# Two halves of the max banks added to the ring of PSUM banks for exp scores, in the last ten steps of attention

## The chip, the cores and the metric

One Trainium2 chip, one of its cores. The metric is the device time of one execution in microseconds (us); lower is better. The engines are named as in the profile: PE is TensorE (PEld its weight loads), DVE VectorE, ACT ScalarE, POOL GpSimd, and SP the engine whose queue issues most DMAs.

## The reference, cut to what matters

Two sequences of 1024 tokens of width 128 pass through four residual layers: attention, a top-1 mixture of experts, a state-space layer and the experts again. Only the attention is touched here:

```python
x = x + attention(layernorm(x))          # 16 heads of width 8, rotary q and k
x = x + experts(layernorm(x))
x = x + state_space(layernorm(x))
x = x + experts(layernorm(x))

scores = einsum('bqhd,bkhd->bhqk', q, k) / sqrt(8)
attn = softmax(scores, axis=-1)
out = einsum('bhqk,bkhd->bqhd', attn, xv)
```

## The kernel before, in words

Each engine runs a program of its own, written out by hand; the engines are ordered by semaphores alone. There are 32 units (a sequence and a head), handled two at a time as 16 pairs. For each pair the kernel first finds the row maxima of the scores (queries on the partitions) and then computes the scores a second time, transposed (keys on the partitions), with the maxima subtracted by two extra rows of the contraction, so that `Exp` can be taken straight out of PSUM.

**The maxima.** A "fill" is two matmuls of 512 columns (`max_scores`, L1344), one for each unit of the pair, into one half of `mbank`, a PSUM tile of two halves of 1024 columns: four banks, `bank[0]` to `bank[3]`. DVE reduces one such half in one instruction (`maximum`, L765). 256 fills are done in all (`FILLS`), and they run ahead of the exponentials by 22 fills (`LEAD`). When a pair's fills are done, DVE and POOL put the maxima together (L776, L612, L615), PE transposes them (`rows_transposed`, L1355) into a bank of the exp ring, ACT copies them out (`rows_out`, L1133), and SP sends them by two DMAs into rows of `qs` (L503); the pair's first score waits for these.

**The exponentials.** The main loop of PE has 128 steps (`ATT_STEPS`), 8 for each pair, one for each block of 128 keys. In a step PE makes four scores (`scores`, L1367), each 128 keys by 512 queries and each a whole PSUM bank: first unit and second unit for the first half of the queries, then the same for the second half. The two units lie in different halves of the contraction rows. ACT takes one `Exp` of each (`exponential`, L1141). Between them PE puts one or two fills, while there are any, and at the end of a step `values_product` (L1381) of the step before: eight matmul instructions into `obank`, after a wait for the fourth exponential of that earlier step.

**The ring.** Scores and the transposed maxima share one numbering, `item`, and three banks: `exp_bank[item % 3]`, which are the two halves of `ebank` and `tbank`. A score waits until the exponential three items before it is done. The numbering of `s_efill` and `s_edone` follows the items.

**The tail.** The last fills are issued in step 116. From then on steps hold four scores and a values product alone. Step 118 begins with the transposed maxima of the last pair (item 487). A pair's `obank` is copied out by ACT (`o_copy`, L1149), the copy is transposed by PE into `bank[0]` or `bank[2]` (`out_transpose`, L1391; in step 122 for the pair before the last, after the loop's last products for the last), divided by DVE (`out_of`, L783 and L787) and added to `x` by POOL (`residual`, L623). The layer norm for the experts (L721, L732) of the second sequence needs the last of these additions; the experts' own PE work follows it. Of the first sequence that layer norm is done during the tail.

Of the kernel before, what the change touches and what calls it, by code (L numbers as in the profile page):

```python
# [10 lines left out]
ACT = mybir.ActivationFunctionType  # L11
AX = mybir.AxisListType

P = 128
# [3 lines left out]
BT = SEQ // P  # L18
# [25 lines left out]
HALF = 512  # L44
# [11 lines left out]
PROB_RING = 3  # L56
MAX_FILLS = 2 * BT
FILLS = PAIRS * MAX_FILLS
LEAD = 22
# [8 lines left out]
def bass_hybrid(nc, t, out, stage=9):  # L68

    ctx = ExitStack()  # L70
    with ctx:
        def sb(name, shape, dt=F32):
            return ctx.enter_context(nc.sbuf_tensor(name, shape, dt))
# [4 lines left out]
        def sem(name):  # L78
            return ctx.enter_context(nc.semaphore(name))
# [35 lines left out]
        slot = sb("slot", [P, TILES], U32)  # L115
# [27 lines left out]
        def sb(name, shape, dt=F32):  # L143
# [17 lines left out]
        qs = sb("qs", [P, QK_RING, SEQ], F32R)  # L161
        ks = sb("ks", [P, QK_RING, SEQ], F32R)
        negmax = sb("negmax", [P, 2, 2, HALVES, BT])
        maxall = sb("maxall", [P, 2, BT])
        maxparts = sb("maxparts", [P, 2, 2, 2, BT])
        maxrows = sb("maxrows", [4 * BT, 2, P])
        probs = sb("probs", [P, PROB_RING, 2, SEQ])
# [43 lines left out]
        bank = [mbank[:, 0, 0:HALF], mbank[:, 0, HALF:SEQ], mbank[:, 1, 0:HALF], mbank[:, 1, HALF:SEQ],  # L211
                ebank[:, 0, :], ebank[:, 1, :], obank[:], tbank[:]]
        exp_bank = [bank[4], bank[5], bank[7]]
# [27 lines left out]
        s_mdone = sem("s_mdone")  # L241
        s_efill = sem("s_efill")
        s_edone = sem("s_edone")
# [82 lines left out]
        def past(eng, semaphore, value):  # L326

            if not isinstance(value, int) or value > 0:
                eng.wait_ge(semaphore, value)

        def max_item(m):

            return m + max(0, (m - 2 * OUT_STEP - LEAD) // MAX_FILLS + 1)
# [5 lines left out]
        def exp_item(e):  # L339

            return e + 1 + min((e // 4 + ROWS_STEP) // BT, PAIRS - 1)
# [5 lines left out]
        def fills_by(s):  # L347

            return min(LEAD + 2 * s, FIRST_LEAD + 3 * s, FILLS)

        def rows_item(p):

            return 4 * (BT * p - ROWS_STEP) + p if p else 0
# [39 lines left out]
        def ys(f, i):  # L393

            return (EXPERTS + 3) * f + i
# [5 lines left out]
        for f in range(2):  # L401
            for i in range(EXPERTS + 3):
                r = ys(f, i) % 2
# [306 lines left out]
        def _(dve):  # L710
# [84 lines left out]
            for s in range(ATT_STEPS + OUT_STEP - BT + 1):  # L795
                if s >= OUT_STEP and (s - OUT_STEP) % BT == 0:
                    out_of((s - OUT_STEP) // BT)
                for m in range(fills_by(s), fills_by(s + 1)):
                    maximum(m)
                if 2 * s + LEAD + 2 == FILLS:  # L800
                    both_halves(PAIRS - 1)
                if s == ATT_STEPS - 10 and stage >= 1:
                    dve.wait_ge(s_res, PAIRS // 2)
                    layernorm(0, 1)
                if s == ATT_STEPS - 8 and stage >= 1:
                    normalise(0, 1)
# [277 lines left out]
        def _(act):  # L1084
# [42 lines left out]
            def rows_out(p):  # L1127

                item = rows_item(p)
                act.wait_ge(s_efill, item + 1)  # L1130
                if p >= 2:
                    act.wait_ge(s_mrow[(p - 2) % QK_RING], 32 * ((p - 2) // QK_RING + 1))
                act.activation(maxrows[:, p % 2, :], exp_bank[item % 3][0:4 * BT, 0:P], ACT.Copy).then_inc(s_edone, 1)  # L1133

            def exponential(e):

                item, s = exp_item(e), e // 4
                act.wait_ge(s_efill, item + 1)
                if e % 4 == 0:
                    past(act, s_pv, s - PROB_RING + 1)  # L1140
                act.activation(probs[:, s % PROB_RING, e % 2, e % 4 // 2 * HALF:(e % 4 // 2 + 1) * HALF], exp_bank[item % 3],  # L1141
                               ACT.Exp, scale=ATT_SCALE).then_inc(s_edone, 1)

            def o_copy(p):
# [4 lines left out]
                act.activation(o_sb[:], bank[6], ACT.Copy).then_inc(s_oc, 1)  # L1149

            rows_out(0)
            for s in range(ATT_STEPS):
                if (s + ROWS_STEP) % BT == 0 and s + ROWS_STEP < ATT_STEPS:
                    rows_out((s + ROWS_STEP) // BT)
                if s >= BT + 1 and (s - 1) % BT == 0:
                    o_copy((s - 1) // BT - 1)
                for e in range(4 * s, 4 * s + 4):
                    exponential(e)
                if 6 <= s < 10:
                    rope_hi(s - 1)  # L1160
# [133 lines left out]
        def _(pe):  # L1294
# [17 lines left out]
            for n in range(1, 5):  # L1312
                side, h = (n - 1) // 2, (n - 1) % 2
# [34 lines left out]
            def rows_transposed(p):  # L1348

                item = rows_item(p)  # L1350
                past(pe, s_edone, item - 2)
                if p == 0:
                    pe.wait_ge(s_earlyc, EARLY_FILLS)
                pe.wait_ge(s_mp, p + 1)
                pe.transpose(exp_bank[item % 3][0:4 * BT, 0:P], maxparts[:, p % 2, :, :, :].rearrange("p u a t -> p (u a t)"),  # L1355
                             ident[:]).then_inc(s_efill, 1)

            def scores(e):

                s = e // 4  # L1360
                p, i, u, h = s // BT, s % BT, e % 2, e % 4 // 2
                item, slot = exp_item(e), p % QK_RING
                if e % (4 * BT) == 0:
                    pe.wait_ge(s_mrow[slot], 32 * (p // QK_RING + 1))
                past(pe, s_edone, item - 2)
                k = slice(SIDE * u, SIDE * u + EXP_K)
                pe.matmul(exp_bank[item % 3], ks[k, slot, i * P:(i + 1) * P], qs[k, slot, h * HALF:(h + 1) * HALF],  # L1367
                          start=True, stop=True).then_inc(s_efill, 1)

            def values_product(s):  # L1370
# [23 lines left out]
            for m in range(FIRST_LEAD):  # L1394
                max_scores(m)
                if m < 2:
                    first_fill(m)
                if m == 1:
                    transpose_tiles(0, xn, range(2, 4))
                for i in range(2, EARLY_FILLS):  # L1400
                    if m == early_at(i):
                        pe.wait_ge(s_trc, 4)
                        first_fill(i)
                if m == MAX_FILLS + 1:
                    rows_transposed(0)
            for s in range(ATT_STEPS + OUT_STEP - BT + 1):
                if (s + ROWS_STEP) % BT == 0 and s + ROWS_STEP < ATT_STEPS:
                    rows_transposed((s + ROWS_STEP) // BT)
                if s >= OUT_STEP and (s - OUT_STEP) % BT == 0:
                    out_transpose((s - OUT_STEP) // BT)  # L1410
                if s < ATT_STEPS:
                    scores(4 * s)
                    scores(4 * s + 1)
                fills = range(fills_by(s), fills_by(s + 1))
                for m in fills[0:1]:
                    max_scores(m)
                if s < ATT_STEPS:
                    scores(4 * s + 2)
                for m in fills[1:]:
                    max_scores(m)  # L1420
                if s < ATT_STEPS:
                    scores(4 * s + 3)
                if 1 <= s <= ATT_STEPS:
                    values_product(s - 1)
# [292 lines left out]
```

## Time and profile before

| | |
|---|---|
| median of 3 runs | 820.06 us (816.51 to 820.3) |
| profiled execution, its own time | 812.7 us |
| span in its profile | 810.9 us |
| mean granted TensorE clock | 0.929 of full speed |
| PE busy | 681.9 us, 84% of the span |
| DVE busy | 572.8 us, 71% |
| ACT busy | 409.4 us, 50% |
| POOL busy | 199.5 us, 25% |
| L1141 `Exp` out of `ebank` and `tbank` | 336 and 176 instructions, mean 603 and 604 ns |
| L765 maxima on DVE | 256 instructions, mean 1221 ns |

How to read it: times inside the profile count from the start of its span. The shares are means over stages of different kinds; attention takes about the first half of the span, the two expert layers and the state-space layer the rest. Matmuls are pipelined, and a row's duration includes the way through the array, so the spacing of starts is the cost of one, not its duration. In a timeline row, "x8" merges eight instructions, and the bracket tells how long the engine had been idle and what ended it.

### The profile page before, as it was taken

To read this page: it belongs to the slowest core of one execution; us is meant where nothing else is said; L and a number is where in the kernel's file an instruction comes from. 1 tells how busy PE (TensorE), PEld (TensorE's weight loads), DVE (VectorE), ACT (ScalarE), POOL (GpSimd) and SP (SyncE) were. 2 spreads that over 40 slices of the span, in tenths; PEclk is the share of its full clock that TensorE was granted. 3 is DMA by queue.
4 is the path that set the end of the run, shared out by engine and by line. 5 is a ranking of instruction groups with operands and counts; after the bars stand their busy time and mean duration, and the time that the engine had idled before them with its cause. 6 is when DMAs were issued, how large, how long until landed. Compare 5 with 4: busy or idle time off the path is not lost.

```text
span 810.9 us, 11705 instructions
## 1 busy us (share of the span) xinstructions
PE 681.9 (84%) x4283; PEld 368.9 (45%) x4283; DVE 572.8 (71%) x1082; ACT 409.4 (50%) x792; POOL 199.5 (25%) x229
## 2 busy tenths in 40 slices
PE   5398999999999999999877879917678797788990
PEld 3243333333333433333223667803146696357780
DVE  3687888888888898888416953344868777696331
ACT  1134877877777787777863212106655431331210
POOL 4343200000000000000100442443134564145242
PEclk9695999999999999999998999967799999799996
DMA  4220232222233356520000122020000000011304
GB/s 120 47 32 1 39 64 50 48 49 49 50 52 53 53 81 78 65 28 9 2 0 1 37 63 79 27 68 1 0 0 1 1 2 1 0 34 51 94 27 120
DMA packets 42944, 31.99 MB, mean 39 GB/s; under 512 B 10428, under 2 KB 38120, under 8 KB 42888
## 3 DMA queue, kind: packets, MB, share of 16 engines
q1 hardware_dynamic: 38360, 25.53, 17.3%
q0 software_dynamic: 2368, 4.41, 1.7%
q10 hardware_dynamic: 2160, 1.31, 0.6%
q8 instruction: 34, 0.56, 0.3%
q14 instruction: 22, 0.18, 0.1%
HBM read 12.74 MB, written 9.86 MB: 28 GB/s over the span
## 4 chain that ended last, share of the span: by engine, by line
PE 51%; DVE 21%; issue 10%; POOL 7%; ACT 5%; DMA 4%; SPq 1%; ACTq 0%; POOLq 0%; DVEq 0%
PE obank L1381 14%; PE ebank L1367 9%; PE mbank L1344 7%; PE tbank L1367 5%; POOL y_dram L658 4%; DVE xbc L986 4%; DVE before L873 4%; DVE before L871 2%; ACT probs L1141 2%; PE mbank L1520 1%; DVE stats L721 1%; PE mbank L1391 1%; DVE xn L732 1%; PE mbank L1600 1%; DMA gathered<-y_dram 1%
## 5 line engine op out<-in xcount | busy, mean ns | idle before, releaser
L765 DVE TENSOR_REDUCE negmax<-mbank 128x2 f32<-128x1024 f32 x256 | 302.6, 1221 | 41.7 <-PE mbank L1344 41.2
L1141 ACT ACTIVATE probs<-ebank 128x512 f32<-128x512 f32 x336 | 188.0, 603 | 58.0 <-PE ebank L1367 36.7
L1367 PE MATMUL ebank<-qs,ks 64*128 64x512 f32 x336 | 136.4, 480 | 4.1 <-ACT probs L1141 3.2
L1381 PE MATMUL obank<-probs,values 128*32 128x512 f32 x1024 | 138.1, 612 | 0.0
L1344 PE MATMUL mbank<-ks,qs 33*128 33x512 f32 x512 | 116.0, 438 | 15.4 <-DMA ks<-halves 13.3
L1141 ACT ACTIVATE probs<-tbank 128x512 f32<-128x512 f32 x176 | 106.3, 604 | 13.0 <-PE ebank L1367 10.6
L1367 PEld LDWEIGHTS ebank<-qs,ks 64*128 64x128 f32 x336 | 53.9, 187 | 97.0 <-ACT probs L1141 72.0
L1367 PE MATMUL tbank<-qs,ks 64*128 64x512 f32 x176 | 83.7, 475 | 3.0 <-ACT probs L1141 2.0
L1344 PEld LDWEIGHTS mbank<-ks,qs 33*128 33x128 f32 x512 | 52.8, 191 | 34.7 <-issue 15.4
L1367 PEld LDWEIGHTS tbank<-qs,ks 64*128 64x128 f32 x176 | 33.0, 188 | 53.4 <-ACT probs L1141 49.4
L647 POOL DMA_INDIRECT sorted_dram<-xn,slot x32 | 39.0, 1219 | 68.9 <-DVE slot L858 61.6
L658 POOL DMA_INDIRECT y_dram<-y_sb,dest x42 | 39.4, 939 | 62.2 <-DVE y_sb L935 53.1
L623 POOL TENSOR_TENSOR x<-x,att 128x128 f32<-128x128 f32 x16 | 7.3, 459 | 187.2 <-DVE att L787 187.2
L1166 ACT ACTIVATE hidden<-mbank,b1T 128x320 f32<-128x320 f32 x28 | 14.8, 527 | 76.3 <-PE mbank L1520 76.3
L986 DVE SCALAR_TENSOR_TENSOR xbc<-before_conv,conv_w,xbc 128x512 f32<-128x512 f32 x48 | 42.0, 887 | 3.8 <-ACT xbc L1238 2.7
L873 DVE TENSOR_SCALAR before<-prow,r 128x512 bf16<-128x512 f32 x96 | 39.4, 482 | 0.0
L612 POOL TENSOR_TENSOR maxparts<-maxall,zeros 128x16 fp32r<-128x16 f32 x16 | 3.5, 221 | 142.5 <-DVE maxall L776 142.5
L1569 PE MATMUL mbank<-xnT,winT 128*128 128x512 f32 x48 | 29.7, 727 | 8.6 <-ACT before_conv L1230 6.4
L1520 PE MATMUL mbank<-sortedT,w 128*128 128x320 f32 x112 | 35.0, 461 | 0.0
L1381 PEld LDWEIGHTS obank<-probs,values 128*32 128x32 f32 x1024 | 20.2, 108 | 32.5 <-ACT probs L1141 22.1
L1462 PE MATMUL obank<-w,hidden 128*128 128x128 f32 x256 | 33.5, 281 | 1.8 <-DVE y_sb L928 1.8
L1487 PEld LDWEIGHTS mbank<-onehot,before 128*128 128x128 bf16 x512 | 21.4, 96 | 28.4 <-DVE before L873 10.9
(231 smaller groups left out, 968.7 us busy)
## 6 DMA issues: line engine op xcount, KB each, us to landing
w<-in_L_ffn_W_dram SPq DMA_DIRECT2D x16, 256.0 KB, 4.4
qs<-halves SPq DMA_DIRECT2D x62, 64.0 KB
ks<-halves SPq DMA_DIRECT2D x62, 64.0 KB
sorted_dram<-zeros SPq DMA_DIRECT2D x2, 1120.0 KB, 11.9
y_dram<-y_sb SPq DMA_DIRECT2D x8, 256.0 KB, 2.5
gathered<-y_dram SPq DMA_DIRECT2D x8, 256.0 KB, 3.8
sorted_x<-sorted_dram SPq DMA_DIRECT2D x14, 129.0 KB, 2.4
x<-in_L_attn_a_x_dram SPq DMA_DIRECT2D x2, 512.0 KB, 5.3
```

The source lines that it names most:

```text
L647: pool.indirect_dma_start(sorted_dram[f][:, :], bass.IndirectOffsetOnAxis(ap=slot[:, i:i + 1], axis=0), xn[:, i, :], None).then_inc(s_scat ...
L658: pool.indirect_dma_start(y_dram[f][:, :], bass.IndirectOffsetOnAxis(ap=dest[0:n, e, m:m + 1], axis=0), y_sb[0:n, yi % 2, m, :], None).the ...
L765: dve.tensor_reduce(negmax[:, p % 2, :, h, i], mbank[:, max_item(m) % 2, :].rearrange("p (u n) -> p u n", u=2), AX.X, ALU.max, negate=True ...
L873: ins = dve.tensor_scalar(before[:, n % RANK_RING, :], columns, pj, None, ALU.is_lt if g < j // 4 else ALU.is_le)
L986: ins = dve.scalar_tensor_tensor(conv_out(u), before_conv[:, c, b, h * HALF + w:h * HALF + w + HALF], conv_w[:, c, w:w + 1], conv_out(u), ...
L1141: act.activation(probs[:, s % PROB_RING, e % 2, e % 4 // 2 * HALF:(e % 4 // 2 + 1) * HALF], exp_bank[item % 3], ACT.Exp, scale=ATT_SCALE). ...
L1344: ins = pe.matmul(mbank[:, item % 2, u * HALF:(u + 1) * HALF], qs[k, slot, i * P:(i + 1) * P], ks[k, slot, h * HALF:(h + 1) * HALF], start ...
L1367: pe.matmul(exp_bank[item % 3], ks[k, slot, i * P:(i + 1) * P], qs[k, slot, h * HALF:(h + 1) * HALF], start=True, stop=True).then_inc(s_ef ...
L1381: ins = pe.matmul(bank[6][q:q + VCOLS, :], values_flat[:, v:v + VCOLS], probs[:, s % PROB_RING, u, h * HALF:(h + 1) * HALF], start=(i == 0 ...
L1462: ins = pe.matmul(bank[6][:, (i % 4) * D:(i % 4 + 1) * D], hidden[:, g % 2, c, (i % 4) * P:(i % 4 + 1) * P], w2[:, 0, c, :], start=(c == 0 ...
L1520: pe.matmul(bank[i][:, 0:CAP], w1[:, e, i * P:(i + 1) * P], sortedT[:, (e - 1) * CAP:e * CAP], start=True, stop=True).then_inc(s_h, 1)
L1569: pe.matmul(bank[n % 4] if n < early else bank[3], winT[:, c * P:(c + 1) * P], xnT[:, b * SEQ + h * HALF:b * SEQ + (h + 1) * HALF], start= ...
```

## The change: what it does, and the diff

From the first score of step 118 (`wide_from`, item 488) the ring has five banks in place of three: the three old ones and `bank[1]` and `bank[3]`, the second halves of the two `mbank` halves. `bank_of` names an item's bank, `bank_free` the wait ahead of writing it. Items 488 to 490 wait as before. The first writers of the two added banks, items 491 and 492, wait until the last maximum has been read. From item 493 on a score waits for the exponential five items before it. No instruction is added, removed or reordered on any engine; 40 of the 512 scores, and their exponentials, are concerned.

```diff
+        wide_from = exp_item(4 * ((FILLS - LEAD) // 2 + 1))
+
+        def bank_of(item):
+
+            if item < wide_from:
+                return exp_bank[item % 3]
+            r = (item - wide_from) % 5
+            return exp_bank[(wide_from + r) % 3] if r < 3 else (bank[1], bank[3])[r - 3]
+
+        def bank_free(item):
+
+            if item < wide_from + 3:
+                return s_edone, item - 2
+            if item < wide_from + 5:
+                return s_mdone, max_item(FILLS - 1) + 1
+            return s_edone, item - 4
...
             def exponential(e):
...
-                act.activation(probs[:, s % PROB_RING, e % 2, e % 4 // 2 * HALF:(e % 4 // 2 + 1) * HALF], exp_bank[item % 3],
+                act.activation(probs[:, s % PROB_RING, e % 2, e % 4 // 2 * HALF:(e % 4 // 2 + 1) * HALF], bank_of(item),
...
             def scores(e):
...
-                past(pe, s_edone, item - 2)
+                past(pe, *bank_free(item))
                 k = slice(SIDE * u, SIDE * u + EXP_K)
-                pe.matmul(exp_bank[item % 3], ks[k, slot, i * P:(i + 1) * P], qs[k, slot, h * HALF:(h + 1) * HALF],
+                pe.matmul(bank_of(item), ks[k, slot, i * P:(i + 1) * P], qs[k, slot, h * HALF:(h + 1) * HALF],
```

`rows_out` and `rows_transposed` take `bank_of` and `bank_free` in the same way.

## Rows read from the trace of the kernel before

**Rows 1.** The page's chain that ended last, shares of the span by line.
```profile
PE obank L1381 14%; PE ebank L1367 9%; PE mbank L1344 7%; PE tbank L1367 5%; POOL y_dram L658 4%; DVE xbc L986 4%; DVE before L873 4%; DVE before L871 2%; ACT probs L1141 2%; PE mbank L1520 1%; DVE stats L721 1%; PE mbank L1391 1%; DVE xn L732 1%; PE mbank L1600 1%; DMA gathered<-y_dram 1%
```

**Rows 2.** Busy times by stretch: stretch, its length, PE, PEld, DVE, ACT, POOL, clock, DMA.
```profile
380.00:393.00 13.00, 12.48 (x77) 4.71 (x76) 12.10 (x29) 9.93 (x21) 0.90 (x3) 1.00 0.00 0
393.00:418.00 25.00, 20.58 (x116) 6.33 (x114) 2.83 (x12) 19.84 (x40) 2.10 (x2) 1.00 0.01 2
```

**Rows 3.** Timeline: one step of the tail, step 123, and the next one's start.
```profile
406.40 0.50 PE L1367 MATMUL ebank<-qs,ks 64*128 64x512 f32 x1
...
406.74 0.39 PE L1367 MATMUL ebank<-qs,ks 64*128 64x512 f32 x1
406.94 0.60 ACT L1141 ACTIVATE probs<-ebank 128x512 f32<-128x512 f32 x1 [0.53 <-PE tbank L1367]
...
407.58 0.49 PE L1367 MATMUL ebank<-qs,ks 64*128 64x512 f32 x1 [0.45 <-ACT probs L1141]
407.91 1.09 ACT L1141 ACTIVATE probs<-ebank 128x512 f32<-128x512 f32 x2
...
408.01 1.06 PE L1381 MATMUL obank<-probs,values 128*32 128x512 f32 x8
...
409.00 0.50 PE L1367 MATMUL tbank<-qs,ks 64*128 64x512 f32 x1
```

**Rows 4.** Timeline: the first scores of step 116, the last with fills, and of 117.
```profile
387.29 0.50 PE L1367 MATMUL tbank<-qs,ks 64*128 64x512 f32 x1
...
389.89 0.50 PE L1367 MATMUL ebank<-qs,ks 64*128 64x512 f32 x2
```

**Rows 5.** Timeline, ACT: five instructions in a row, earlier in attention.
```profile
378.94 0.60 ACT L1149 ACTIVATE o_sb<-obank 128x512 f32<-128x512 f32 x1
...
379.91 1.09 ACT L1141 ACTIVATE probs<-ebank 128x512 f32<-128x512 f32 x2
...
380.87 0.63 ACT L1141 ACTIVATE probs<-tbank 128x512 f32<-128x512 f32 x1
```

**Rows 6.** Timeline: last maxima combined, last maxima copied, first exponential of step 118.
```profile
390.46 0.18 DVE L776 TENSOR_TENSOR maxall<-negmax 128x16 f32<-128x16 f32 x1
...
392.82 0.27 ACT L1133 ACTIVATE maxrows<-ebank 32x128 f32<-32x128 f32 x1 [0.33 <-PE ebank L1355]
...
393.25 0.60 ACT L1141 ACTIVATE probs<-tbank 128x512 f32<-128x512 f32 x1 [0.15 <-PE ebank L1367]
```

**Rows 7.** Timeline: the first pair's maxima copied, and the score that waits for them.
```profile
60.52 0.27 ACT L1133 ACTIVATE maxrows<-ebank 32x128 f32<-32x128 f32 x1 [1.59 <-PE ebank L1355]
...
63.50 0.79 PE L1367 MATMUL ebank<-qs,ks 64*128 64x512 f32 x1 [0.92 <-DMA qs<-maxrows]
```

**Rows 8.** Timeline: copy of `obank`, its transpose, first exponential after it (steps 121, 122).
```profile
400.65 0.60 ACT L1149 ACTIVATE o_sb<-obank 128x512 f32<-128x512 f32 x1
...
403.22 0.66 PE L1391 MATMUL mbank<-ident,o_sb 128*128 128x128 f32 x4
...
404.33 1.09 ACT L1141 ACTIVATE probs<-ebank 128x512 f32<-128x512 f32 x2 [1.13 <-PE ebank L1367]
```

**Rows 9.** Timeline: first exponential of the last step, and the last values product's first weights.
```profile
417.33 0.60 ACT L1141 ACTIVATE probs<-tbank 128x512 f32<-128x512 f32 x1 [0.53 <-PE tbank L1367]
...
419.45 0.16 PEld L1381 LDWEIGHTS obank<-probs,values 128*32 128x32 f32 x8 [0.89 <-ACT probs L1141]
```

**Rows 10.** Timeline: PE's first work after the second sequence's layer norm.
```profile
429.63 1.97 PE L1306 MATMUL mbank<-ident,xn 128*128 128x128 f32 x8 [6.48 <-DVE xn L732]
```

**Rows 11.** Busy times by stretch, as rows 2, while that work runs.
```profile
429.00:431.00 2.00, 1.37 (x7) 1.38 (x8) 0.57 (x3) 0.22 (x1) 0.00 (x0) 0.50 0.04 8
```

**Rows 12.** Timeline, early attention: a fourth score, the products after it, the next score.
```profile
73.93 0.79 PE L1367 MATMUL ebank<-qs,ks 64*128 64x512 f32 x1
...
74.65 1.93 PE L1381 MATMUL obank<-probs,values 128*32 128x512 f32 x8
...
76.52 0.79 PE L1367 MATMUL ebank<-qs,ks 64*128 64x512 f32 x1
```

More of the change, by code:

```diff
@@ L1132, in rows_out @@
                     act.wait_ge(s_mrow[(p - 2) % QK_RING], 32 * ((p - 2) // QK_RING + 1))
-                act.activation(maxrows[:, p % 2, :], exp_bank[item % 3][0:4 * BT, 0:P], ACT.Copy).then_inc(s_edone, 1)
+                act.activation(maxrows[:, p % 2, :], bank_of(item)[0:4 * BT, 0:P], ACT.Copy).then_inc(s_edone, 1)
             def exponential(e):
@@ L1354, in rows_transposed @@
                 pe.wait_ge(s_mp, p + 1)
-                pe.transpose(exp_bank[item % 3][0:4 * BT, 0:P], maxparts[:, p % 2, :, :, :].rearrange("p u a t -> p (u a t)"),
+                pe.transpose(bank_of(item)[0:4 * BT, 0:P], maxparts[:, p % 2, :, :, :].rearrange("p u a t -> p (u a t)"),
                              ident[:]).then_inc(s_efill, 1)
@@ L1364, in scores @@
                     pe.wait_ge(s_mrow[slot], 32 * (p // QK_RING + 1))
-                past(pe, s_edone, item - 2)
+                past(pe, *bank_free(item))
                 k = slice(SIDE * u, SIDE * u + EXP_K)
-                pe.matmul(exp_bank[item % 3], ks[k, slot, i * P:(i + 1) * P], qs[k, slot, h * HALF:(h + 1) * HALF],
+                pe.matmul(bank_of(item), ks[k, slot, i * P:(i + 1) * P], qs[k, slot, h * HALF:(h + 1) * HALF],
                           start=True, stop=True).then_inc(s_efill, 1)
```

## The prediction

> **What bounds the kernel now.** I read the page's chain first. The values products (L1381) and scores (L1367) of attention carry the largest shares of it, and the exponentials (L1141) only 2% [rows 1]. The chain thus runs through PE, but a share doesn't tell why PE starts a matmul when it does. So I took the stretch that the change touches by itself. With the fills gone, between 393 and 418 us, DVE works for 2.83 us of 25, PE for 20.58 and ACT for 19.84, where from 380 to 393 DVE had 12.10 of 13 [rows 2]. No engine is full in the tail, so something there waits in a circle.
>
> The timeline of one step shows the circle. Two scores start at 406.40, the third at 406.74; the first exponential starts at 406.94; the fourth score starts only at 407.58, and its bracket names ACT as what it waited for: the first exponential began at 406.94, lasted 0.60, and three banks are all there are. The values product follows at 408.01, and the next step's first score at 409.00 [rows 3]. The period is 409.00 - 406.40 = 2.60 us, put together from 1.18 (first score to fourth, by way of an exponential), 0.43 (fourth score to products) and 0.99 (products to next score). In step 116, when two fills were still interleaved, the period was also 389.89 - 387.29 = 2.60 [rows 4]: the tail lost DVE's work and PE's fills and didn't become any shorter. That is the room for this change.
>
> **What the change does, part by part.** In code it only swaps bank addresses and the values waited for; counts on all engines stay the same, so no instruction has to be paid for. What moves is the fourth score, and after it everything on PE.
>
> *PE's step.* With five banks the fourth score waits for an exponential five items back, which belongs to the step before. While that has been done, it can start beside the third, as the second does beside the first. PE's step is then 0.34 (first to third score) + 0.43 + 0.99 = 1.76 us [rows 3].
>
> *ACT's step.* Four exponentials that find their scores ready follow each other at the pitch of the run at 378.94: four pitches to 380.87, 1.93 us, so 0.483 each [rows 5]. ACT's step is 1.93 us, more than PE's 1.76: ACT becomes the bound.
>
> *The circle that is next.* The product of step s waits for that step's fourth exponential, and the scores of step s+2 stand behind this product in PE's order. An exponential releases PE 0.64 us after its start (406.94 to 407.58); product to score is 0.99; score to exponential 0.54 (406.40 to 406.94) [rows 3]. That is 2.17 us from a fourth exponential to the first one of two steps later. ACT itself gets there after 0.48 + 1.93 = 2.41 us. The margin is 0.24 us, so this circle isn't the bound, but only just. In ACT's rhythm the fourth score is released by the third exponential of the step before and still is early enough for the product behind it: third exponential plus 0.64 plus 0.43 is 1.07, and the fourth exponential (0.48 later) plus 0.64 is 1.12. So the period is 1.93 us.
>
> A page figure beside this, by itself: the Trainium skill, "ScalarE: Activation LUTs", section "What ACT_TABLE_LOAD costs", gives an instruction with immediate operands 186 ns plus 0.833 ns per column, and an overlap of 93 ns between two in a row. Estimated from that, a pitch would be 0.52 us and the step 2.08, and the saving some 4.7 us instead of the 5.9 below. The row's 0.483 is for these very instructions, so I keep the row.
>
> *Entry.* The added banks are free when the last maximum is read; it was combined at 390.46, and the first writer comes after 393 (step 118's third score waits for the copy of the last maxima, which began at 392.82 [rows 6]). So that wait costs nothing. The first exponential of step 118, at 393.25, stays where it is [rows 6], and the first faster step is 118.
>
> *The last pair's maxima.* SP's two DMAs start from the copy at 392.82, which isn't moved, while the score that needs them, the first of step 120, comes earlier. For the first pair the score started 63.50 - 60.52 = 2.98 us after the copy's start [rows 7], so here they land by about 395.80. The score of step 120 stands behind the product of step 118, which follows that step's fourth exponential (393.25 + 3 x 0.483 = 394.70): 394.70 + 0.64 + 0.99 = 396.33. Hidden, with 0.5 us to spare; if the landing were 1 us later, 0.5 us would come late, of which 0.24 lies in the margin above.
>
> *Steps 121 and 122.* The copy of `obank` stands in ACT's order ahead of step 121's exponentials and costs a pitch, 0.50 by the bigger spacing (before it fell into ACT's idle time at 400.65 [rows 8]). It starts at 393.25 + 3 x 1.93 = 399.04. The product of step 120 waits for it: 399.04 + 0.64 = 399.68. Then 0.99 for it, 0.57 for the transpose (403.22 to the score, which lies 0.54 ahead of the exponential at 404.33 [rows 8]) and 0.54: the first exponential of step 122 can start at 401.78. ACT would be there at 399.04 + 0.50 + 1.93 = 401.47. This holds ACT for 0.31 us.
>
> *The sum.* From the first exponential of step 118 to that of step 127 is 417.33 - 393.25 = 24.08 us before [rows 6, 9]. After: 9 x 1.93 + 0.50 + 0.31 = 18.18. Saved: 5.9 us. The end of attention hangs on the fourth exponential of step 127 in both kernels: the last product began at 419.45, right behind it [rows 9]. So these 5.9 us reach `o_copy`.
>
> *What comes behind.* The residual, the second sequence's layer norm and PE's transposes at 429.63 follow in one line, in which PE waits 6.48 us for DVE [rows 10]. No transfer runs from 380 to 418 to speak of (DMA share 0.00 and 0.01 [rows 2]), so no DMA can be late, and the line moves as a whole. Only the clock may differ: those transposes ran at a granted clock of 0.50 [rows 11], its lower level of 1.2 GHz, after that idle time, and when it falls and returns may shift against the work. The row's eight transposes took 1.97 us; I give this and the similar places later in the program 2 us either way.
>
> Bounds of the one unseen rhythm: if no exponential overlapped another the step would be 4 x 0.60 = 2.40 us and the saving 9 x 0.20 = 1.8; if PE's 1.76 could set it, 9 x 0.84 = 7.6. I take 1.93, for the instructions and their sizes are those of the row.
>
> **The rivals.**
>
> *A hand-over keeps ACT waiting.* Each exponential waits for its score as before, or a fixed delay in the new order eats the 0.24 us margin. For it: the margin is thin. Against: the five-in-a-row of ACT was reached with three banks whenever scores were ready [rows 5]. Saving 0 to 1.8 us: 818.3 to 820. That the change does nothing at all (banks not free in time) ends there too, and the dates 390.46 and 393 speak against it.
>
> *The gain is given back after attention*, by a clock that stays low for longer or by a wait that doesn't move. Against: the one line of waits behind the last product, without a DMA in it. For: the clock is low at its end [rows 11]. With 4 us or more given back: 818 to 820.
>
> *Slower: PE's clock falls in the tail.* At the lower level a score is followed by products 74.65 - 73.93 = 0.72 later and these by a score 76.52 - 74.65 = 1.87 later [rows 12]; with 0.34 doubled the step of PE is 0.68 + 0.72 + 1.87 = 3.27 us, 0.67 above 2.60. Over 9 steps the kernel would be 6 us slower, 826. It decides as soon as more than about half the tail ran so (5.9 lost against 12 in all). Against: in the tail before, PE paused 0.45 us in every step [rows 3] and the granted clock stayed at 1.00 [rows 2]; in the new rhythm it pauses for less, 1.93 - 1.76 = 0.17. The Trainium skill, "TensorE: Matmul & The Clock Gate", section "A second HAM failure mode: psum-queue depth-cycling", names a kernel that cycles through PSUM banks and loses its full clock again and again by the short pauses between its groups of matmuls. By that rule the added bank cycling would end here; the trace so far, which cycles through three banks at 1.00, doesn't bear it out.
>
> *More than forecast*: the clock returns earlier behind attention, another 2 us: 812.
>
> **How the numbers follow.** The profiled execution took 812.7 us, its span 810.9, and the median of the runs shown is 820.06, 0.9% above it. The saving is a fixed stretch, so I take 5.9 us off both: 806.8 for a profiled execution, and 814.2 on the scale of the median. Chances: forecast 0.72 (its own range 812.2 to 816.2), hand-over or no effect 0.10, given back 0.09, more than forecast 0.05, clock and slower 0.04. The range reaches from 820.06 - 7.6 - 2 = 810.4 to 820.06 - 1.8 = 818.3. About 0.5%, 4.1 us, is what can be told from no change here; the forecast lies beyond that by 1.8 us, so part of its range, some 0.08, falls within. Faster by more: 0.72 - 0.08 + 0.05 = 0.69 and, for a small loss in the scale of the median, 0.68; within: 0.27; slower: 0.05.
>
> **What would show it.** Right: the tail's period 1.93 us from step 118 on, ACT's brackets in it empty but for one near step 122; two pairs of scores in each step, the second 0.34 behind the first, or its last member behind the third exponential; the first transposes at about 423.7 in place of 429.63. Wrong: a bracket on each step's first exponential with PE behind it (the hand-over), a clock under 1.00 before 412, or a tail that is 5.9 us shorter with a span that isn't.

## The result and the profile after

| | before | after |
|---|---|---|
| median of 8 runs each | 817.83 us (813.23 to 820.3) | 809.87 us (808.04 to 815.81) |
| ratio of times, 95% interval | | 0.9925, 0.9899 to 0.995 |
| profiled execution, its span | 812.7 us, 810.9 | 810.85 us, 809.0 |
| first exponential of step 118 to the last products' weights | 26.20 us | 20.65 us |

The kernel became 0.75% faster; 5.9 us of 820.06 had been forecast, 0.72%. The kernel before came out lower in its further runs than in the three on which the forecast was made; on their scale the ratio gives 0.9925 x 820.06 = 813.9 us against 814.2. Taken as it stands, the median after, 809.87, lies 0.5 us below the lower end of the range.

The busy times of the tail come first (columns as in [rows 2]):

```profile
391.00:412.00 21.00, 19.53 (x128) 6.49 (x130) 2.76 (x11) 20.30 (x41) 2.10 (x2) 1.00 0.01 2
```

In [rows 2] ACT was busy for 19.84 us of a tail of 25; now it is busy for 20.30 of 21. ACT's work is the same, and the tail has shrunk to it. The clock stayed at 1.00.

One step of the changed tail, step 125, beside the step of [rows 3]:

```profile
404.91 0.51 PE L1385 MATMUL mbank<-qs,ks 64*128 64x512 f32 x2
...
405.25 0.39 PE L1385 MATMUL tbank<-qs,ks 64*128 64x512 f32 x1
405.38 0.18 PEld L1385 LDWEIGHTS ebank<-qs,ks 64*128 64x128 f32 x1 [0.18 <-ACT probs L1159]
405.38 0.50 PE L1385 MATMUL ebank<-qs,ks 64*128 64x512 f32 x1
405.58 1.22 ACT L1159 ACTIVATE probs<-mbank 128x512 f32<-128x512 f32 x2
405.87 0.16 PEld L1399 LDWEIGHTS obank<-probs,values 128*32 128x32 f32 x8 [0.31 <-ACT probs L1159]
405.87 1.07 PE L1399 MATMUL obank<-probs,values 128*32 128x512 f32 x8
406.54 0.76 ACT L1159 ACTIVATE probs<-tbank 128x512 f32<-128x512 f32 x1
...
406.87 0.50 PE L1385 MATMUL ebank<-qs,ks 64*128 64x512 f32 x1
```

Two scores start at 404.91 and the third at 405.25. The fourth starts at 405.38, 0.13 behind it and not 0.84 as in [rows 3]. Its matmul has no bracket, as PE is still at work on the third, but its weights have one, 0.18 us for ACT: it is released by the third exponential of the step before (started at 404.63), the second of the two forms that the prediction allowed. The products' weights wait for ACT too (0.31 us), for the fourth exponential of the step before. PE now follows ACT. The next step begins at 406.87: a period of 1.96 us against 2.60. ACT's rows have no bracket: in this step it never waits. But look at its durations. An exponential that lasted 0.60 us at the head of a short burst lasts 0.76 at 406.54; its start is only 0.48 behind the one before, while its end falls ever further behind its start. The products, which wait for ends, go at 1.96, so an exponential costs 0.49 and not the 0.483 of [rows 5].

The entry, to be read against [rows 6, 7]:

```profile
388.31 0.18 DVE L794 TENSOR_TENSOR maxall<-negmax 128x16 f32<-128x16 f32 x1
...
391.00 0.50 PE L1385 MATMUL mbank<-qs,ks 64*128 64x512 f32 x1
...
391.10 0.60 ACT L1159 ACTIVATE probs<-tbank 128x512 f32<-128x512 f32 x1 [0.16 <-PE ebank L1385]
...
393.22 1.06 PE L1399 MATMUL obank<-probs,values 128*32 128x512 f32 x8
...
394.21 0.19 PEld L1385 LDWEIGHTS mbank<-qs,ks 64*128 64x128 f32 x2 [0.84 <-DMA qs<-maxrows]
```

The last maxima were combined at 388.31; the first score in an added bank starts at 391.00, beside the third, and ahead of the step's first exponential at 391.10. The wait for the added banks cost nothing. The first score of step 120 (weights at 394.21) carries the name of the DMA that brings the last maxima in its bracket. That is only the wait that came last: it starts 0.99 after the products at 393.22, as every such score does, so the DMA wasn't late.

Steps 121 and 122 as in [rows 8], and the end as in [rows 9]:

```profile
396.85 0.73 ACT L1167 ACTIVATE o_sb<-obank 128x512 f32<-128x512 f32 x1
...
397.72 1.06 PE L1399 MATMUL obank<-probs,values 128*32 128x512 f32 x8 [0.58 <-ACT o_sb L1167]
...
398.76 0.78 ACT L1159 ACTIVATE probs<-tbank 128x512 f32<-128x512 f32 x1
...
399.83 1.08 ACT L1159 ACTIVATE probs<-ebank 128x512 f32<-128x512 f32 x2 [0.30 <-PE ebank L1385]
```

```profile
410.36 1.34 ACT L1159 ACTIVATE probs<-mbank 128x512 f32<-128x512 f32 x2
411.75 0.16 PEld L1399 LDWEIGHTS obank<-probs,values 128*32 128x32 f32 x8 [1.80 <-ACT probs L1159]
```

The copy of `obank` at 396.85 took 0.73, and the products that wait for it follow 0.87 behind its start, not 0.64. ACT holds until 399.83; by its own pace it would have started 0.48 behind 398.76, so the hold is 0.59 us, not 0.31. At the end the fourth exponential of step 127 starts at 410.36 + 0.48 = 410.84, and the last products 0.91 behind it; by [rows 9] it was 419.45 - (417.33 + 1.45) = 0.67 before.

Behind attention, the row that answers to [rows 10]:

```profile
421.94 1.97 PE L1324 MATMUL mbank<-ident,xn 128*128 128x128 f32 x8 [6.48 <-DVE xn L750]
```

The idle time of 6.48 us and the 1.97 us of the eight transposes are the same to the hundredth. This row comes 7.69 us earlier than before, of which 2.15 us were there ahead of step 118 (391.10 against 393.25), where the two kernels do the same work. From the last products' weights to this row it is 421.94 - 411.75 = 10.19 us, and 429.63 - 419.45 = 10.18 before: what the tail saved arrives here whole.

### The profile page after: what moved, and what is told of

The parts are those of the page before. It is cut to its first block, busy times and chain, and to the rows that moved or that the text cites. A ratio compares the mean times of both kernels' runs of the same rounds, so it can differ in the third digit from the quotient of the medians.

```text
span 809.0 us, 11705 instructions
## 1 busy us (share of the span) xinstructions
PE 680.6 (84%) x4283; PEld 370.1 (46%) x4283; DVE 572.5 (71%) x1082; ACT 408.8 (51%) x792; POOL 199.5 (25%) x229
## 4 chain that ended last, share of the span: by engine, by line
PE 49%; DVE 21%; issue 10%; POOL 7%; ACT 6%; DMA 4%; SPq 1%; ACTq 0%; POOLq 0%; DVEq 0%
PE obank L1399 13%; PE ebank L1385 9%; PE mbank L1362 7%; PE tbank L1385 5%; POOL y_dram L676 4%; DVE xbc L1004 4%; DVE before L891 4%; ACT probs L1159 3%; DVE before L889 2%; PE mbank L1538 2%; DVE stats L739 1%; PE mbank L1409 1%; DVE xn L750 1%; PE mbank L1618 1%; PE mbank L1587 1%
## 5 line engine op out<-in xcount | busy, mean ns | idle before, releaser
L1159 ACT ACTIVATE probs<-ebank 128x512 f32<-128x512 f32 x326 | 183.2, 608 | 53.4 <-PE ebank L1385 35.3
L1385 PE MATMUL ebank<-qs,ks 64*128 64x512 f32 x326 | 131.8, 478 | 1.5 <-DMA qs<-maxrows 0.9
L1159 ACT ACTIVATE probs<-tbank 128x512 f32<-128x512 f32 x170 | 103.4, 609 | 11.9 <-PE ebank L1385 10.1
L1385 PE MATMUL tbank<-qs,ks 64*128 64x512 f32 x170 | 80.5, 474 | 1.2 <-ACT probs L1159 0.3
L1538 PE MATMUL mbank<-sortedT,w 128*128 128x320 f32 x112 | 37.5, 487 | 0.0
```

Of the source, the lines that this page charges most:

```text
L1385: pe.matmul(bank_of(item), ks[k, slot, i * P:(i + 1) * P], qs[k, slot, h * HALF:(h + 1) * HALF], start=True, stop=True).then_inc(s_efill, 1)
L1538: pe.matmul(bank[i][:, 0:CAP], w1[:, e, i * P:(i + 1) * P], sortedT[:, (e - 1) * CAP:e * CAP], start=True, stop=True).then_inc(s_h, 1)
```

## The experiments

**The five banks, without the depth.** Every score still waits for the exponential three items back.

```diff
         def bank_free(item):
-            if item < wide_from + 3:
-                return s_edone, item - 2
-            if item < wide_from + 5:
-                return s_mdone, max_item(FILLS - 1) + 1
-            return s_edone, item - 4
+            return s_edone, item - 2
...
                 past(pe, *bank_free(item))
+                if item == wide_from + 3:
+                    pe.wait_ge(s_mdone, max_item(FILLS - 1) + 1)
```

> The five banks of the change are used, but a score still waits for the exponential three items before it, as in the kernel before. Theory (the fourth score's wait for the step's own first exponential was the circle): steps of 2.60 us from step 118 on, attention as long as before, ratio to before 1.000 within 0.3%. Rival (spreading scores over more banks is what helps, whatever the wait): steps near 1.95 us and a ratio near 0.9925.

Measured: 1.0018 of before (0.9982 to 1.0054). The timeline of PE in a step of its tail:

```profile
407.07 0.49 PE L1383 MATMUL tbank<-qs,ks 64*128 64x512 f32 x1
...
408.25 0.50 PE L1383 MATMUL mbank<-qs,ks 64*128 64x512 f32 x1 [0.45 <-ACT probs L1155]
...
408.68 1.06 PE L1397 MATMUL obank<-probs,values 128*32 128x512 f32 x8
...
409.68 0.50 PE L1383 MATMUL mbank<-qs,ks 64*128 64x512 f32 x1
```

The fourth score, into an added bank, waits for ACT (408.25, 1.18 behind the first), the products follow 0.43 later, and the step takes 409.68 - 407.07 = 2.61 us. Banks alone give nothing; what counts is the depth of the wait that they allow.

**A ring of four.** `bank[3]` stays out.

```diff
-            r = (item - wide_from) % 5
-            return exp_bank[(wide_from + r) % 3] if r < 3 else (bank[1], bank[3])[r - 3]
+            r = (item - wide_from) % 4
+            return exp_bank[(wide_from + r) % 3] if r < 3 else bank[1]
...
-            if item < wide_from + 5:
+            if item < wide_from + 4:
                 return s_mdone, max_item(FILLS - 1) + 1
-            return s_edone, item - 4
+            return s_edone, item - 3
```

> Only one of the two halves joins, so the ring has four banks and a score waits four items back. Theory (circle of products, scores and exponentials, worked out from the rows): the fourth score waits for the fourth exponential of the step before, 0.64 us after its start, the products follow 0.43 later, the next scores 0.99 and the exponential 0.54 after that: 2.60 us from a fourth exponential to the first one two steps on, so a step of (2.60 + 1.45) / 2 = 2.03 us, about 0.9 us more in nine steps than with five banks; ratio to before about 0.994. Rival (ACT alone is the bound with four banks too): steps of 1.93 to 1.96 us as with five. Rival (the gain needs the fifth bank): steps of 2.4 us or more.

Measured: 0.9938 (0.9914 to 0.9962), which can't be told from five banks. The trace can. A step of its tail:

```profile
408.79 1.06 PE L1399 MATMUL obank<-probs,values 128*32 128x512 f32 x8
409.66 0.62 ACT L1159 ACTIVATE probs<-mbank 128x512 f32<-128x512 f32 x1
...
410.32 0.60 ACT L1159 ACTIVATE probs<-tbank 128x512 f32<-128x512 f32 x1
...
410.76 1.07 PE L1399 MATMUL obank<-probs,values 128*32 128x512 f32 x8
```

Products come at 408.79 and 410.76, 1.97 us apart, and then at 412.87, 2.11 later. One turn of the circle takes two steps, 412.87 - 408.79 = 4.08 us, so 2.04 a step beside the 2.03 expected. ACT ends one exponential started at 409.66 and starts the next only at 410.32, 0.66 later and not 0.48: it waits again. The whole tail, from the first exponential of step 118, takes 414.41 - 393.28 = 21.13 us against 20.65: 0.48 more, half of the 0.9 expected. Up to the first exponential of step 127 it is 0.71 more (412.29 - 393.28 = 19.01 us against 409.40 - 391.10 = 18.30); at the end 0.24 comes back, as the last products start 0.67 behind the last exponential and not 0.91. So the first added bank brings 5.1 us and the second half a microsecond.

**Less work for ACT.** The exponentials of the wide ring cover 384 columns of 512.

```diff
-                act.activation(probs[:, s % PROB_RING, e % 2, e % 4 // 2 * HALF:(e % 4 // 2 + 1) * HALF], bank_of(item),
+                n = HALF if item < wide_from else 3 * HALF // 4
+                act.activation(probs[:, s % PROB_RING, e % 2, e % 4 // 2 * HALF:e % 4 // 2 * HALF + n], bank_of(item)[:, 0:n],
                                ACT.Exp, scale=ATT_SCALE).then_inc(s_edone, 1)
```

> As the change, but the 40 exponentials of the wide ring cover only 384 of their 512 columns, so a quarter of the last pair's and half-pair's probabilities keep older values. Theory (ACT is the bound in the changed tail): the pitch of an exponential falls from 0.48 to about 0.38 us, ACT's step to 1.5, and the step falls to what is next, PE's 1.76 us or the circle of two steps at about (2.07 + 1.13) / 2 = 1.6: 1.76, some 1.6 us less than the changed kernel in nine steps. Rival (PE or the circle already sets 1.96): the step stays at 1.93 to 1.96 us with gaps on ACT.

Measured: 0.9904 (0.9874 to 0.9934). A step of its tail:

```profile
404.52 0.50 PE L1386 MATMUL mbank<-qs,ks 64*128 64x512 f32 x1
...
404.86 0.39 PE L1386 MATMUL ebank<-qs,ks 64*128 64x512 f32 x2
...
405.18 1.06 PE L1400 MATMUL obank<-probs,values 128*32 128x512 f32 x8
...
406.18 0.50 PE L1386 MATMUL mbank<-qs,ks 64*128 64x512 f32 x2
```

The step takes 406.18 - 404.52 = 1.66 us, and the tail 411.71 - 393.84 = 17.87, 2.78 us less than with full exponentials (1.6 had been put down). ACT was the bound of the changed tail. What comes next is PE, at 0.34 + 0.32 + 1.00: its step was put at 1.76, with the 0.43 that a lone fourth score takes before the products; when the fourth starts beside the third, it is 0.32.

**The products ahead of the fourth score.** The kernel before, three banks, PE's order changed in every step. The 2.60 us also stand in the steps with maxima [rows 4], so if the same circle sets them, it might be cut there too.

```diff
-                if s < ATT_STEPS:
-                    scores(4 * s + 3)
                 if 1 <= s <= ATT_STEPS:
                     values_product(s - 1)
+                if s < ATT_STEPS:
+                    scores(4 * s + 3)
```

> The kernel before with three banks throughout; only PE's order is changed: in every step the values product of the step before comes ahead of the fourth score. Theory (the circle first exponential, fourth score, products, next scores sets 2.60 us in the steps with maxima too): the products no longer stand behind the fourth score's wait, the step falls to DVE's two maxima at the pitch of an unbroken run, 2.27 us, or to PE's order, up to 2.45: 16 to 35 us less over some 108 such steps, ratio to before 0.957 to 0.98. In the tail the step falls to about 2.1 us without added banks. Rival (in the steps with maxima DVE or the banks of the maxima set 2.60): those steps stay at 2.60 us and the ratio is 0.993 to 1.000.

Measured: 1.0283 (1.0239 to 1.0326), slower; both theories missed. A step with maxima:

```profile
201.75 0.50 PE L1367 MATMUL tbank<-qs,ks 64*128 64x512 f32 x1
...
202.29 0.60 ACT L1141 ACTIVATE probs<-tbank 128x512 f32<-128x512 f32 x1 [0.77 <-PE tbank L1367]
...
202.94 0.50 PE L1367 MATMUL tbank<-qs,ks 64*128 64x512 f32 x1 [0.21 <-ACT probs L1141]
...
202.95 0.73 PE L1344 MATMUL mbank<-ks,qs 33*128 33x512 f32 x2
...
203.61 1.06 PE L1381 MATMUL obank<-probs,values 128*32 128x512 f32 x8
...
204.60 0.50 PE L1367 MATMUL ebank<-qs,ks 64*128 64x512 f32 x1
```

Behind the products three scores start at once (201.75: the fourth of this step and the first two of the next), and now the third score of the next step is the one that finds no bank: it waits for the exponential at 202.29 and starts at 202.94, 1.19 behind the burst, the 1.18 of [rows 3] in another place. A fill (202.95) lies between it and the products, which therefore follow 0.67 later and not 0.43: 1.19 + 0.67 + 0.99 = 2.85. In its tail, where there are no fills, two products are 2.60 apart:

```profile
427.40 1.06 PE L1381 MATMUL obank<-probs,values 128*32 128x512 f32 x8
...
430.00 1.06 PE L1381 MATMUL obank<-probs,values 128*32 128x512 f32 x8
```

So with three banks, and four scores between two products that stay in one piece, one score always waits for an exponential of the burst behind the products. Reordering only chooses which.

**The same, with the fills out of the way.** Both fills of a step ahead of its third score.

```diff
-                for m in fills[0:1]:
+                for m in fills:
                     max_scores(m)
                 if s < ATT_STEPS:
                     scores(4 * s + 2)
-                for m in fills[1:]:
-                    max_scores(m)
-                if s < ATT_STEPS:
-                    scores(4 * s + 3)
                 if 1 <= s <= ATT_STEPS:
                     values_product(s - 1)
+                if s < ATT_STEPS:
+                    scores(4 * s + 3)
```

> Three banks throughout, products ahead of the fourth score as in the run that was slower by 2.8%, but both fills of a step now lie ahead of its third score, in the time in which PE waits for an exponential anyway. Theory, mended after that run (with three banks and the products in one piece, one score in four always waits for the exponential of the first of the burst that follows the products, wherever it stands in the order): 1.19 + 0.43 + 0.99 = 2.60 us per step in the steps with maxima, against 2.85 in that run; ratio to before 0.995 to 1.006. Rival (the order with the products first costs by itself, for instance by holding back the fourth exponential): steps stay at 2.85 us and the ratio near 1.028.

Measured: 1.0174 (1.0126 to 1.0221), between the two. Two stretches show why:

```profile
226.90 0.50 PE L1367 MATMUL ebank<-qs,ks 64*128 64x512 f32 x2
...
229.50 0.50 PE L1367 MATMUL ebank<-qs,ks 64*128 64x512 f32 x1
```

```profile
201.28 0.50 PE L1367 MATMUL tbank<-qs,ks 64*128 64x512 f32 x1
...
202.54 0.50 PE L1344 MATMUL mbank<-ks,qs 33*128 33x512 f32 x2 [0.29 <-DVE negmax L765]
...
202.88 0.40 PE L1367 MATMUL tbank<-qs,ks 64*128 64x512 f32 x1
...
203.21 1.06 PE L1381 MATMUL obank<-probs,values 128*32 128x512 f32 x8
```

From 226.90 to 229.50 the step takes 2.60, as the mended theory has it. But at 202.54 the second fill waits for DVE (the bracket), since both halves of `mbank` are taken, and the third score behind it starts 1.60 after the burst and not 1.19. The next products come 2.93 behind those before (203.21 and 200.28). The order of before has only one fill ahead of the third score, and the fourth, which waits anyway, behind the second. The mended theory holds for the steps without that wait. Over eight steps, from the products at 197.20 to those at 219.88, it is 22.68 us, and in the kernel before 21.97 (196.84 to 218.81). Of these 0.71 us the step with the wait has 0.32 (2.93 for 2.61), and the step in which the copied `obank` is transposed 0.28 (3.48 for 3.20), the cause of which isn't shown. Some 14 such groups make 10 us of the 14 that the ratio stands for; the rest stays open.

**One step earlier.** `wide_from` at step 117.

```diff
-        wide_from = exp_item(4 * ((FILLS - LEAD) // 2 + 1))
+        wide_from = exp_item(4 * ((FILLS - LEAD) // 2))
```

> The change with five banks from step 117 on, one step earlier: the first added bank is taken by that step's fourth score, the second by the transposed maxima of the last pair. Theory: the fourth score of step 117 no longer waits for its first exponential (0.85 us after the third score, in the profile after), so the step loses about 0.6 us if the last maximum has been read by then, which the rows put 0.6 us before that score; from the first exponential of step 117 to the first weights of the last products 22.6 us against 23.5 in the changed kernel and 28.9 before; ratio to before 0.992 within 0.4%, not to be told from the change by the time alone. Rival (the transposed maxima wait for POOL and PE in order, so that step 118 starts no earlier): the same length as the changed kernel.

Measured: 0.9917 (0.9891 to 0.9942). First exponentials of step 117, last maxima combined, the weights of the step's fourth score, and of the last products:

```profile
390.72 1.08 ACT L1159 ACTIVATE probs<-ebank 128x512 f32<-128x512 f32 x2 [0.54 <-PE ebank L1385]
390.76 0.17 DVE L794 TENSOR_TENSOR maxall<-negmax 128x16 f32<-128x16 f32 x1
390.78 0.18 PEld L1385 LDWEIGHTS mbank<-qs,ks 64*128 64x128 f32 x1 [0.29 <-DVE negmax L783]
...
413.59 0.16 PEld L1399 LDWEIGHTS obank<-probs,values 128*32 128x32 f32 x8 [1.80 <-ACT probs L1159]
```

The fourth score starts at 390.78. Its bracket shows that it had to wait for the last maximum, which it doesn't at step 118; the expectation had put that maximum 0.6 us ahead of the score, and the score itself moved forward by more than half a microsecond. From 390.72 to 413.59 are 22.87 us, where the changed kernel takes 411.75 - 388.28 = 23.47: 0.60 less, as expected from the fourth score (22.6 had been put down). This is the shortest tail with the full work; the timed runs can't tell it from the change.

**Both kernels again**, for one profile each.

> The changed kernel once more. Theory (what the first profile after gave back behind attention, 5.8 us, is the clock's states falling otherwise in one execution): the tail again takes 20.6 us from the first exponential of step 118 to the last products, and the part from the last products to the end of the span, 397.3 us in the first profile, comes out otherwise, between 391 and 398. Rival (the shorter tail itself lengthens what follows): 397 again, 5 or 6 us more than before.

> The kernel before once more. Theory as for the changed kernel run again: the tail takes 26.2 us, and the part behind the last products, 391.4 us in the first profile, lies anywhere between 391 and 398. Rival: 391 to 392 again, so that the changed kernel's 397 would belong to the change.

The first exponential of step 118 and the last products' weights, of the changed kernel and then of the kernel before:

```profile
393.27 0.60 ACT L1159 ACTIVATE probs<-tbank 128x512 f32<-128x512 f32 x1 [0.16 <-PE tbank L1385]
...
413.92 0.16 PEld L1399 LDWEIGHTS obank<-probs,values 128*32 128x32 f32 x8 [1.80 <-ACT probs L1159]
```

```profile
391.42 0.60 ACT L1141 ACTIVATE probs<-tbank 128x512 f32<-128x512 f32 x1 [0.15 <-PE ebank L1367]
...
417.67 0.16 PEld L1381 LDWEIGHTS obank<-probs,values 128*32 128x32 f32 x8 [0.88 <-ACT probs L1141]
```

The tails take 20.65 and 26.25 us again. From there to the end of the span it is 806.7 - 413.92 = 392.8 us and 812.0 - 417.67 = 394.3, where the first profiles had 397.3 and 391.5. With the old tail the three profiles (the run with five banks at the old depth has it too) give 391.5, 394.3 and 396.8 us, with shorter tails 392.8, 394.2, 395.0, 397.3 and 397.5. The part behind attention scatters by some 5 us in either group and by 6 over all eight, with means of 394.2 and 395.4, so one pair of profiles can't show what the change brings to the span. An example of this scatter, from the chain of the first profile after and then of the second:

```profile
480.82 7.29 PE mbank L1538 x16
```

```profile
483.07 4.50 PE mbank L1538 x16
```

The same 16 matmuls, 7.29 and 4.50 us: the granted clock from 480 to 489 was 0.64 in the first and from 482 to 490 1.00 in the second.

## Why the prediction was right, and where its terms were off

*What bounds.* The circle of 1.18 + 0.43 + 0.99 was the right reading: with the old depth it stays at 2.61 whatever the banks.

*ACT becomes the bound.* Right, and shown by the shortened exponentials. The pitch of 0.483 was read from four intervals; over a tail that pauses once, starts come at 0.48 and ends at 0.49. From the figures of the Trainium skill, "ScalarE: Activation LUTs", section "What ACT_TABLE_LOAD costs", the pitch was estimated as 0.52; the trace has 0.49.

*The next circle.* It was given 0.24 us of margin in two steps, which is 1.81 us a step, and PE 1.76. PE's term was too big: 1.66 in the run where ACT steps back. That the margin is real shows in ACT's empty brackets, and the ring of four, with its circle a little longer, loses it. But it shrinks, since PE follows ACT's ends and these fall ever further behind the starts: from a step's first score to its first exponential it is 0.80 us in step 123 (400.96 to 401.76) and only 0.57 in step 127 (408.83 to 409.40), where 0.54 is the least, when ACT has to wait ([rows 3]). The fixed 0.64 for a release was too small, and the tail ended just before that told.

*Entry and last maxima.* Right: neither cost anything.

*The hold at step 122.* Mis-sized: 0.59 us, not 0.31. The release behind an ACT instruction was taken as 0.64, from the first instruction after a pause; in an unbroken run the copy's end comes later, and the products followed 0.87 behind its start. The end of the tail loses 0.24 us in the same way (0.91 for 0.67).

*The sum.* 5.9 us forecast; in the profile 26.20 - 20.65 = 5.55, and 5.60 in the second pair. By terms: 0.28 lost in the hold, 0.24 at the end, and some 0.2 won back by starts at 0.48. The medians differ by 8.0 us, and the interval of the ratio stands for 4.1 to 8.3. That the ratio came out so near the forecast is therefore in part luck: the tail accounts for 5.6 us of it, and whether the rest is more than scatter isn't shown.

*What comes behind.* The line of waits moved as a whole. The 2 us either way for the clock were too little for a single profile: behind the tail two profiles of the changed kernel differ by 4.5 us (397.3 and 392.8), and the first pair's span had shrunk by 1.9 us only. Medians of eight runs even out part of that.

*The rivals.* No hand-over kept ACT waiting: its only bracket behind the first exponential of step 118 is the 0.30 us ahead of 399.83. "Given back" is what the two first spans alone would suggest (397.3 against 391.5 us behind the tail); the second pair turned it round (392.8 against 394.3), and the lower end of the interval, 4.1 us, leaves room for 1.5 us given back at most. "More than forecast" isn't excluded by the medians, but no profile shows an earlier return of the clock as its cause. The clock didn't fall in the tail: 1.00 from 391 to 412. What the Trainium skill, "TensorE: Matmul & The Clock Gate", section "A second HAM failure mode: psum-queue depth-cycling", tells of a kernel that loses its clock in short pauses while it cycles through banks, this trace doesn't show.

## What to carry to other kernels

Two engines that hand buffers round run at the sum of their latencies, not at the busier one's pace, until the ring is deep enough that each wait refers to the round before; write that circle down from one step's rows, and count how many buffers take the wait out of it. Then look for the next circle, over two rounds: here it still held the ring of four at 2.04 us a step. The fourth bank brought 5.1 of 5.6 us. Reordering the issue within a ring that is too short only moves the wait to another instruction. And where a profile's span scatters by several us, compare the stretch that the change touches, not the span.

## What the runs showed of the hardware that had not been expected

In an unbroken run of 24 ACT instructions of 128x512, from 399.83 to 411.70, starts kept a pitch of 0.48 us while durations grew from 0.60 to 0.86 us (the last pair, 410.36, takes 1.34 together): the ends came at 0.49. In the ring of four, where ACT pauses again and again, they stayed below 0.70. Who waits for such an instruction pays the longer time, so the mean duration of a short burst is too small for a long one.
